# One router call for two pairs of tiles, its passes alternating between column groups

### What does this kernel compute?

```python
h = embedding(x)                              # einsum of A[x] and B
h = h + attention(layernorm(h))               # per token, over 16 heads; ends in ... @ Wo.T + bo
xf = layernorm(h).reshape(-1, 256)            # 4096 x 256
logits = xf @ Wr.T                            # 4096 x 48, the router
vals, idx = top_k(logits.T, 128)              # per expert
w = softmax(vals)
y = gelu(xf[idx] @ W1 + b1) @ W2 + b2         # per expert, in 4 slices
h = h + scatter_add(y * w, idx)
```

### Which lines change?

The router is called once for two pairs, in the first half of the next loop round, behind the transpose of the next even pair. It has the same passes as two calls before, but for each half h of the contraction it takes the left buffer's pass into output columns 0 to 47 and then the right buffer's into columns 64 to 111. The calls in the second half of the loop and the one ahead of the loop are gone. The lists of the other engines are as before.

```diff
-            def router(p, k):
-
-                pe.wait_ge(t_xT_sb, p + 1)
-                wait_from_first(pe, t_lg_sb, p - 1)
+            def router(i):
+
+                pe.wait_ge(t_xT_sb, 2 * i + 2)
+                wait_from_first(pe, t_lg_sb, 2 * i)
                 for h in range(NH2):
-                    last = pe.matmul(att_ps[64 * k:64 * k + NX, k, 0:2 * P], wr_sb[:, h, :], xn2T[:, k, h, :],
-                                     start=(h == 0), stop=(h == NH2 - 1))
-                last.then_inc(t_lg, 1)
+                    for k in range(2):
+                        last = pe.matmul(att_ps[64 * k:64 * k + NX, k, 0:2 * P], wr_sb[:, h, :], xn2T[:, k, h, :],
+                                         start=(h == 0), stop=(h == NH2 - 1))
+                        if h == NH2 - 1:
+                            last.then_inc(t_lg, 1)
 
 
             xn2_transpose(0, 0)
             wo_product(2, 0)
             xn2_transpose(1, 1)
-            router(0, 0)
             wo_product(3, 1)
             with pe.Fori(1, NT // 4 - 1) as i:
-                for k in range(2):
-                    xn2_transpose(2 * i + k, k)
-                    router(2 * i + k - 1, 1 - k)
-                    wo_product(2 * i + k + 2, k)
-            for k in range(2):
-                xn2_transpose(NT // 2 - 2 + k, k)
-                router(NT // 2 - 3 + k, 1 - k)
-            router(NT // 2 - 1, 1)
+                xn2_transpose(2 * i, 0)
+                router(i - 1)
+                wo_product(2 * i + 2, 0)
+                xn2_transpose(2 * i + 1, 1)
+                wo_product(2 * i + 3, 1)
+            xn2_transpose(NT // 2 - 2, 0)
+            router(NT // 4 - 2)
+            xn2_transpose(NT // 2 - 1, 1)
+            router(NT // 4 - 1)
```

### Where does the old version spend its time?

How to read it: one execution, slowest core, us unless ns; L and a number is a source line. 1 busy time by engine, 2 the same in 40 slices (tenths; PEclk the granted TensorE clock), 3 DMA queues, 4 the chain that set the end, 5 groups by cost and what they waited for, 6 DMA issues and landing times.

```text
span 669.5 us, 15344 instructions
## 1 busy us (share of the span) xinstructions
PE 561.3 (84%) x5348; PEld 447.8 (67%) x5348; DVE 314.8 (47%) x854; ACT 275.9 (41%) x643; POOL 244.1 (36%) x248
## 2 busy tenths in 40 slices
PE   2689699999999997799910179999999999999993
PEld 1236565766666666666500169999999999989992
DVE  5242363725355242677799833333434333333332
ACT  2244266545466544445410034444444444444441
POOL 7663043433112102333400043535344444446522
PEclk9998799999999998999965569999999999999997
DMA  3257325363545427367699418999989998893422
GB/s 104 57 162 189 76 85 140 103 163 94 151 106 145 125 81 122 120 206 223 201 363 414 195 55 246 288 298 281 277 280 288 284 289 274 273 282 57 69 25 24
DMA packets 97389, 120.77 MB, mean 180 GB/s; under 512 B 58688, under 2 KB 79040, under 8 KB 91200
## 3 DMA queue, kind: packets, MB, share of 16 engines
q1 hardware_dynamic: 81920, 90.25, 42.3%
q0 software_dynamic: 15424, 29.90, 19.0%
HBM read 88.66 MB, written 31.46 MB: 179 GB/s over the span
## 4 chain that ended last, share of the span: by engine, by line
PE 56%; DMA 13%; DVE 10%; issue 6%; SPq 6%; POOL 4%; ACT 4%; POOLq 0%; DVEq 0%; ACTq 0%
PE att_ps L817 21%; PE att_ps L650 7%; PE bank L830 6%; DMA out<-work,y_t 4%; PE bank L632 4%; PE bank L690 4%; DMA qkv_dram<-work 3%; DVE y_t L1242 3%; SPq L380 3%; SPq L386 3%; DMA big<-qkv_dram 3%; PE bank L807 2%; POOL rows_sb L477 2%; PE att_ps L670 2%; PE att_ps L754 2%
## 5 line engine op out<-in xcount | busy, mean ns | idle before, releaser
L817 PE MATMUL att_ps<-work,big 128*128 128x128 f32 x1536 | 188.7, 277 | 0.0
L817 PEld LDWEIGHTS att_ps<-work,big 128*128 128x128 f32 x1536 | 182.5, 193 | 1.4 <-issue 0.2
L1065 ACT ACTIVATE work<-att_ps,y_t 128x128 f32<-128x128 f32 x384 | 109.4, 368 | 150.6 <-PE att_ps L817 150.6
L583 POOL DMA_INDIRECT out<-work,y_t x48 | 75.9, 1582 | 134.8 <-DMA out<-work,y_t 51.0
L632 PE MATMUL bank<-work 128*128 128x512 f32 x192 | 93.7, 614 | 0.6 <-ACT work L908 0.6
L496 POOL DMA_DIRECT2D qkv_dram<-work x48 | 27.7, 577 | 150.7 <-ACT work L923 94.2
L569 POOL DMA_INDIRECT work<-xn_dram,y_t x48 | 47.5, 989 | 73.0 <-DVE y_t L1303 55.5
L1332 DVE TENSOR_SCALAR work<-bank,y_t 128x128 f32<-128x128 f32 x96 | 29.3, 347 | 91.7 <-PE bank L830 87.1
L670 PE MATMUL att_ps<-big,prob_t 128*32 128x64 f32 x1024 | 55.0, 394 | 5.8 <-ACT prob_t L942 5.8
L670 PEld LDWEIGHTS att_ps<-big,prob_t 128*32 128x32 f32 x1024 | 48.3, 149 | 16.0 <-ACT prob_t L942 8.0
L632 PEld LDWEIGHTS bank<-work 128*128 128x128 f32 x192 | 34.9, 198 | 32.3 <-issue 31.6
(11 more groups left out here) (143 smaller groups left out, 679.4 us busy)
## 6 DMA issues: line engine op xcount, KB each, us to landing
big<-W SPq DMA_DIRECT2D x48, 1024.0 KB, 5.9
qkv_dram<-work POOLq DMA_DIRECT2D x48, 256.0 KB, 3.0
big<-qkv_dram SPq DMA_DIRECT2D x192, 64.0 KB, 2.9
big<-W SPq DMA_DIRECT2D x48, 256.0 KB, 8.4
work<-h_dram SPq DMA_DIRECT2D x16, 256.0 KB, 2.9
out<-work SPq DMA_DIRECT2D x16, 256.0 KB, 2.9
xn_dram<-work SPq DMA_DIRECT2D x16, 256.0 KB, 2.1
h_dram<-work POOLq DMA_DIRECT2D x28, 128.0 KB
```

Of the source, the lines that this page charges most:

```text
L583: pool.indirect_dma_start(out=out, out_offset=bass.IndirectOffsetOnAxis(ap=rows, axis=0), in_=y_sb[:, e % 4, :], in_offset=None, compute_o ...
L817: last = pe.matmul(h_bank[2 * k + half][:, q * P:(q + 1) * P], w1[:, h, ss, mh * P:(mh + 1) * P], xgT[:, k, h * P:(h + 1) * P], start=(h = ...
L1065: last = sc.activation(act[:, k, n, :], h_bank[2 * k + half][:, q * P:(q + 1) * P], ACT.Gelu, bias=b1_sb[:, bass.ds(e * SUB * MH + n, 1)])
```

### How fast was the old version?

| | before |
|---|---|
| time, median of 3 runs | 671.52 us (668.96 to 677.32) |
| profiled execution, its time | 671.36 us |
| profiled execution, its span | 669.5 us |
| TensorE matmul busy | 561.3 us (84%) |
| VectorE busy | 314.8 us (47%) |
| ScalarE busy | 275.9 us (41%) |
| 300 to 310 us, busy: TensorE matmul, VectorE, ScalarE | 10.00, 7.70, 4.82 us |
| granted TensorE clock, 290 to 330 us | 1.00 |

### What was expected?

The prediction took a ring of waits, as tight as TensorE in the router stage, to grow from 6.9 to about 7.9 us through ScalarE's order. Six projections, 6 x 1.0 = 6 us, gave a forecast of 677.8 us, between 671 and 684.

### Faster or slower?

Slower: a run takes 1.5% more time than it did.

The changed kernel takes 681.54 us (median of 6 runs, 677.77 to 686.87) beside 670.71 us for the kernel before (6 runs, 667.61 to 677.32). The ratio is 1.0154, 95% interval 1.0107 to 1.0200: 7.2 to 13.4 us slower.

The account below looks back on a forecast made before the run.

Parts of the forecast that it names:

- the reason it named: ScalarE's unchanged order: left layout behind a logits copy that waits for the double router; ring grows from 6.9 to about 7.9 us.
- 6 us more: Router stage: six left projections, 4 to 14, each round 1.0 us longer, all of it reaching the end.
- That TensorE's saved time would bring nothing: Router stage: about 0.9 us of TensorE time saved per two pairs, but the ring grows and TensorE idles.
- a ring of waits: Router stage: left projection, VectorE's sum and normalisation, transpose, router, next left projection; 6.91 us, as tight as TensorE.
- The mis-sized term: Left half, double router's start to projection: about 2.0 us instead of 0.99 us, through logits, copy, layout and handovers.
- The left logits were to be ready: In the double router: left half's logits ready some 0.95 us after its start, ahead of ScalarE's copy.
- 0.3 us were put down for the copy: ScalarE's left logits copy: 0.3 us between the logits being ready and the 0.62 us layout.
- The forecast's own sum: Whole kernel: the ring's 6 x 1.0 = 6 us added to the time before, stated as 677.8 us.
- The rival named in the prediction: Router loop: layouts arrive in time, TensorE alone bounds it, 8 x 0.9 us go, 664.5 us; no separate chance given.
- its other condition: The rival's condition that TensorE alone bounds the router loop, so 8 x 0.9 us go.

### Why the prediction came out as it did

The time moved the way the prediction said, for the reason it named, and within its range (671 to 684 us); the size was too small. It forecast 6 us more and got 10.8 us by the medians, 7.2 to 13.4 us by the interval.

**The main cause** is the order of ScalarE's list. ScalarE copies the logits of an even pair of tiles (the left half) out of PSUM, TensorE's output memory, and then lays out the attention's result for a later projection of the left half. Before the change the router of that pair had run half a loop round earlier. After it the copy waits for the double router, which stands right ahead of that projection, and the layout, which depends on no router, waits behind the copy. ScalarE idled 2.37 us there in each round, the projection started 2.41 us after the router's start instead of 0.99 us, and the round went from 6.91 to 8.39 us, in five rounds of six (the first grew by 1.17 us). Issuing the layout ahead of the copy, with nothing else of the change undone, brought the round back to 6.91 us and the time to 672.16 us beside 673.02 us before. Putting the late layout alone into the old kernel, by a wait and without any double router, made its round 8.03 us, its stage 6.76 us longer and its time 681.26 us. The Trainium skill, "PSUM — Partial Sum Buffer", section "Engine vs sequencer instructions", calls ScalarE's queue strictly first in, first out; these traces agree, as the ready layout stood still for the 2.37 us.

**That TensorE's saved time would bring nothing** was right. The prediction took two routers of 1.98 us to an estimated 1.1 us, by the ratio of 0.068 to 0.123 us that two kinds of passes of the expert layer show; measured were 1.05 to 1.07 us. TensorE's work in the stage fell from 48.42 to 40.69 us. But a ring of waits, projection, sum and normalisation on VectorE, transpose, router and again projection, was as long before the change as TensorE's own work in a round, 6.91 us, and in it one router of 0.99 us was replaced by a double one of about the same length. With the layout put first, TensorE had 6.8 us less to do than before, waited 6.8 us for the normalisation, and the stage was only 0.3 us shorter. The round fell, to 6.49 us, only with the double router moved behind the projection and both layouts issued ahead of the logits copies.

**The mis-sized term** was the way from the router's start to the projection: 2.0 us forecast, 2.41 us measured. Two steps in it were short. The left logits were to be ready 0.95 us into the double router; but both column groups run side by side to its end, and the copy started 1.14 us after the router's start (306.47 to 307.61), a handover included. And 0.3 us were put down for the copy; in the old trace the layout started 0.27 us behind the copy's start, and now it was 0.59 us. Between the two starts the chain now shows 0.25 us for the end of ScalarE's loop (307.69 to 307.94) and 0.26 us for the layout's own register work (307.94 to 308.20); the old chain shows neither, as ScalarE's layout was not waited for. A further 0.08 us a round went into the projection itself, 2.01 instead of 1.93 us in the chain. So a round grew by 1.48 us where 1.0 was forecast, and the stage by 8.80 us where 6 was. The forecast's own sum, 671.5 and 6 us, makes 677.5 and not 677.8 us; the 0.3 us have no term.

**What the prediction had no term for**: the medians differ by 2.0 us more than the stage does. In the two profiled executions the part behind the stage took 338.18 us with the change and 335.37 us before, and there TensorE waited 4.2 us for the experts' gathered tokens, 1.9 us before. In the other runs it was 1.0 us with the layout put first, 1.0 us with the router moved behind the projection, 4.9 us with the old kernel's layout held back and 6.7 us with the double router's left matmuls all ahead of its right ones. The three kernels with a long stage have the long waits, but each kernel has one trace, and 8.8 us lie inside the interval of the change; whether the stage causes these waits is open. So is why, with the router moved behind the projection, a stage of 47.32 us, 2.65 us below before, left the median at 671.57 us; its profiled execution, at 668.41 us the shortest of its ten, did keep the gain, with 335.2 us behind the stage.

**The rival named in the prediction**, 664.5 us if TensorE's work alone bounded the loop (8 x 0.9 us off 671.5 us makes 664.3), would have needed the layouts in time and no ring through VectorE. With the layouts in time the kernel took 672.16 us and TensorE still waited 6.8 us for VectorE, so its other condition doesn't hold.

### What carries over to other kernels?

When an instruction that others wait for is moved on one engine, go through the unchanged lists of its consumers: what stands behind the instruction that now waits longer, and who needs that? Here two instructions of ScalarE in the other order are worth 9 us a stage. And before pricing a saving on the busiest engine, add up one full round of waits through the others; where that ring is as long as the engine's own work, the saving buys nothing by itself. Here 6.8 us less of TensorE's work shortened the stage by 0.3 us.

### What did the hardware show that was not expected?

Matmuls for two column groups overlap without being alternated. With both matmuls of the left group issued first and then both of the right one, the eight instructions took 1.07 us, as in alternation (1.05 to 1.07 us), where a single router's four take 0.99 us. The records have them start two at a time, and the last two to start, 0.014 us apart, are the ones that count the left and the right router as done, though in the program four instructions of the right group stand behind the left one's last. The Trainium skill, "TensorE: Matmul & The Clock Gate", "Part 3: Packing small matmuls — row/col tiling", has matmuls start and end strictly in program order. By that rule the right group's first instruction would start behind the left group's fourth, about 0.74 us in by the 0.25 us that one of the four takes, and the whole would last some 1.7 us, an estimate from the 0.99 us row. The measured 1.07 us, and at the lower clock 1.95 us with both logits copies starting right behind it, differ from it, and the measurement decides.

What ScalarE's sequencer does between two instructions shows once a wait falls just ahead of them: 0.59 instead of 0.27 us from the copy's start to the layout's, with 0.25 us in the chain for the loop's end and 0.26 us for the layout's register work. Behind a wait without a loop's end, in the old kernel with its layout held back, the layout started 0.36 us after the router (308.36 to 308.72).
